# The first pair of heads in two halves of keys, a new order of the start, and the output projections on other engines

### What does this kernel compute?

```python
xn = layernorm(x)                                   # x: 1 x 2048 x 128
q, k, v = split(xn @ w_qkv.T)                       # 16 heads of 64
fenc = fourier @ w_fproj.T + b_fproj
q = q * cos + rotate_half(q) * sin + fenc           # k likewise
attn = softmax(q @ k.T * 64 ** -0.5)
attention = (attn @ v) @ w_out.T + b_out
# 8 experts, top 2, each with a capacity; hidden = silu(xn @ w_gate.T)
experts = sum(combine[:, e] * (hidden @ w_down[e].T) for e in range(8))
out = x + attention + experts
```

### What was edited?

The first pair takes its first four turns with the maximum of keys 0 to 1023 (`HALF_MAX`, `mneg_half`), and its last four with the maximum of all keys. Sums and values of the two halves are kept apart (`oT` in two column ranges, a second fold and a second `den`, named pair -1), and a factor from the difference of the two maxima (`fc`) joins them. So `me` and `mq` run once more, and the projection of the first pair has 16 matmuls instead of 8. `START` now reaches to the end of the first pair's turns. The order of the first loads is another. In pairs 0 to 6 ACT scales the projection and POOL adds it to `acc`, where DVE did both. In the last pair DVE makes two of its three additions of sums one turn later, two steps of the experts' choice move by a turn, and the result is stored in two parts.

```diff
+DVE_ADDS = {ALL - 5: ALL - 7, ALL - 4: ALL - 6, ALL - 1: ALL - 2}
+HALF = TURNS // 2
 START = [
...
-    ("rk", 0, 2), ("kk", 0, 2), ("f3", 2), ("kf", 0, 1), ("vw",), ("xt", 3), *mx_events(0, 1, 0), ("kf", 0, 2), ("xl", 3), ("kn", 0, 1),
-    ("wh", 1), *mx_events(0, 2, 0), ("ql", 0), ("rk", 0, 3), ("kk", 0, 3), ("vl",), ("f3", 3), *mx_events(0, 1, 1), ("wl", 1),
-    ("kf", 0, 3), *mx_events(0, 2, 1), ("kn", 0, 2), *mx_events(0, 3, 0), ("gx",), ("kn", 0, 3), *mx_events(0, 3, 1), ("me", 0),
-    ("kk", 1, 0), ("v", 0, 1), ("qp", 1), ("mq", 0), ("v", 0, 0),
+    ("lv", 0), ("wh", 0), ("ln", 0), ("xt", 0), ("lv", 1), ("xl", 0), ("ln", 1), ("wl", 0), ("f3", 0), ("rk", 0, 0), ("wf",),
+    ("kk", 0, 0), ("xt", 1), ("kf", 0, 0), ("fe", 0), ("qp", 0), ("f3", 1), ("qs", 0), ("xl", 1), ("fe", 1), ("f3", 2), ("lv", 2),
+    ("qh", 0), ("rk", 0, 1), ("ln", 2), ("ql", 0), ("kk", 0, 1), ("kn", 0, 0), ("lv", 3), *mx_events(0, 0, 0), ("kf", 0, 1), ("xt", 2),
+    ("kn", 0, 1), ("xl", 2), ("ln", 3), ("vw",), *mx_events(0, 1, 0), *mx_events(0, 0, 1), ("kk", 0, 2), ("xt", 3), ("rk", 0, 2), ("vl",),
+    ("xl", 3), ("f3", 3), *mx_events(0, 1, 1), ("gx",), ("kk", 0, 3), ("v", 0, 5), ("wh", 1), ("rk", 0, 3), ("kf", 0, 2), ("kf", 0, 3),
+    ("kn", 0, 2), *mx_events(0, 2, 1), ("wl", 1), ("me", -1), ("kn", 0, 3), ("qp", 1), ("kk", 1, 0), ("qs", 1), ("mq", -1),
+    *mx_events(0, 3, 1), ("S", 0), ("fe", 2), ("kk", 1, 1), ("v", 0, 3), ("qh", 1), ("v", 0, 0), *mx_events(0, 2, 0), ("S", 1),
+    ("kf", 1, 0), *mx_events(0, 3, 0), ("O", 0), ("fe", 3), ("kl", 1, 0), ("me", 0), ("wn", 2), ("wh", 2), ("S", 2), *mx_events(1, 0, 0),
+    ("v", 0, 1), ("kf", 1, 1), ("kk", 1, 2), ("mq", 0), ("v", 0, 4), ("kl", 1, 1), ("v", 0, 2), ("wl", 2), ("S", 3), *mx_events(1, 0, 1),
...
+    *mx_events(1, 2, 0), ("O", 3), ("den", -1), ("fc",), *mx_events(1, 3, 1), ("S", 7), ("wn", 3), *mx_events(1, 3, 0), ("O", 4),
+    ("me", 1), ("O", 5), ("kf", 2, 0), ("mq", 1), ("qh", 2), ("kl", 1, 3), ("kk", 2, 1), ("ql", 2),
 ]
-             ("hd",): 57, ("rank", 2): 57, ("rank", 3): 57, ("ct",): 60, ...
+             ("hd",): 57, ("rank", 2): 57, ("rank", 3): 58, ("ct",): 59, ...
@@ sync: order of the first loads
             load_tables(0)
+            load_waves(0)
+            load_tables(1)
+            load_waves(1)
             load_x(2)
-            load_waves(0)
+            load(wv_raw, wv_in, wv_here)
             load_x(3)
-            load_tables(1)
-            load(wv_raw, wv_in, wv_here)
-            load_waves(1)
...
-            load(out, result[:, :].rearrange("p (b d) -> p b d", d=D), out_there)
+            for i in range(OWN_BLOCKS):
+                sp.wait_ge(result_ready, i + 1)
+                load(out[:, i, :], result[:, D * i:D * (i + 1)], out_there)
@@ tensor
+                minus_max = mq[1] if t < HALF else mq[s]
...
+                to = slice(OWN, 2 * OWN) if p == 0 and n >= HALF else slice(0, OWN)
...
+                    count = OWN_BLOCKS * (1 if p else 2)
@@ scalar
+                elif kind == "pj" and ev[1] < PAIRS - 1:
...
+                    for i in range(OWN_BLOCKS):
+                        at = slice(D * i, D * (i + 1))
+                        ins = act.activation(parts[:, h, at], to[:, at], ACT.Identity, scale=inverse[:, i, h:h + 1])
@@ vector
+                    if ev == HALF_MAX:
+                        wait_read(dve, ev)
+                        dve.tensor_reduce(mneg_half[:, :], mparts[:, :, 0:CHUNKS // 2], AX.X, ALU.max, negate=True).then_inc(mneg_ready, 1)
...
-                elif kind == "pj":
...
+                elif ev[0:2] == ("pj", PAIRS - 1):
@@ gpsimd
+                elif kind == "pj" and ev[1] < PAIRS - 1:
...
+                    pool.tensor_tensor(acc[:, :], acc[:, :], parts[:, h, :], ALU.add).then_inc(parts_added, 1)
```

More of the change, by code:

```diff
@@ L60, in reader @@
 def reader(ev):
+    if ev[0] == "pj" and ev[1] < PAIRS - 1:
+        return "act"
     return "low" if ev == ("xt", 0) else READER[ev[0]]
@@ L180, in make_plan @@
         rows.get(t, []).sort(key=lambda ev: ev[0] != "pj" and ev not in early)
-        if t % TURNS == TURNS - 1 and t < ALL:
+        if t % TURNS == TURNS - 1 and TURNS <= t < ALL:
             order = ("mx", "me", "S")
@@ L198 @@
 assert len(set(EVENTS)) == len(EVENTS)
+HALF_MAX = [ev for ev in EVENTS if ev[0:2] == ("mx", 0) and ev[2] < CHUNKS // 2][-1]
+FIRST_MAX = [[ev for ev in EVENTS if ev[0:2] == ("mx", p)][0] for p in range(PAIRS)]
+LAST_MAX = [[ev for ev in EVENTS if ev[0:2] == ("mx", p)][-1] for p in range(PAIRS)]
+assert all(EVENTS.index(ev) > EVENTS.index(HALF_MAX) for ev in EVENTS if ev[0:2] == ("mx", 0) and ev[2] >= CHUNKS // 2)
 FILLS = [ev for ev in EVENTS if ev[0] in READER]
@@ L256, in block_kernel @@
         mwide = sb("mwide", [P, OWN_BLOCKS, P])
+        mneg_half, mround = sb("mneg_half", [P, 2 * OWN_BLOCKS]), [sb(f"mround{s}", [P, 2 * OWN_BLOCKS], F32R) for s in range(2)]
+        apart, factor, den_half, inverse_half = (sb(n, [P, OWN_BLOCKS, 2]) for n in ("apart", "factor", "den_half", "inverse_half"))
         inverse = sb("inverse", [P, OWN_BLOCKS, 2])
         o_raw = sb("o_raw", [P, OWN])
+        parts = sb("parts", [P, 2, OWN_BLOCKS * D])
         acc, result = sb("acc", [P, OWN_BLOCKS * D]), sb("result", [P, OWN_BLOCKS * D])
@@ L270, in block_kernel @@
         ahead, comb = sb("ahead", [P, OWN_BLOCKS, EXPERTS]), sb("comb", [P, OWN_BLOCKS, EXPERTS])
+        o_half, parts_half = result, hT
         x = probs[:, SLOTS // 2:SLOTS, :, :, :].rearrange("p s h j q -> p (s h j q)").rearrange("p (b d) -> p b d", d=D)
@@ L305, in block_kernel @@
         folded, o_copied = sem("folded"), sem("o_copied")
+        biased, parts_added, half_added = sem("biased"), sem("parts_added"), sem("half_added")
+        rounded, apart_ready, factor_ready, inverse_ready = sem("rounded"), sem("apart_ready"), sem("factor_ready"), sem("inverse_ready")
         logits_ready, gates_ready, mask_ready, result_ready = sem("logits_ready"), sem("gates_ready"), sem("mask_ready"), sem("result_ready")
         def slot(ev):
-            return scores_at[:, ev[1] % 2, :] if ev[0] == "xt" else ring[PLACE[ev] % RING_SLOTS]
+            if ev[0] == "xt":
+                return scores_at[:, ev[1], :] if ev[1] < 2 else oT[:, :]
+            return ring[PLACE[ev] % RING_SLOTS]
         def wait_low(eng, n):
@@ L325, in sum_count, with sums_set @@
         def sum_count(t):
-            return ADDS * (t // TURNS) + max(t % TURNS, 1)
+            if t < TURNS:
+                return t - (t > HALF) if t else 1
+            return ADDS * (t // TURNS) - 1 + max(t % TURNS, 1)
+        def sums_set(t):
+            return 1 if t < HALF else t // TURNS % 2
         def add_up(eng, t):
             p, n = divmod(t, TURNS)
-            if n == 0 or t == ALL - 1:
+            if n == 0 or t in (HALF, ALL - 1):
                 return
-            to = sums[:, p % 2, :, :, :].rearrange("p a b c -> p (a b c)")
+            to = sums[:, sums_set(t), :, :, :].rearrange("p a b c -> p (a b c)")
             new, old = (probs[:, s % SLOTS, :, :, :].rearrange("p a b c -> p (a b c)") for s in (t, t - 1))
             eng.wait_ge(exp_done, t + 1)
-            if n == 1:
-                if p >= 2:
+            fresh = n == 1 or t == HALF + 1
+            if fresh:
+                if p:
                     eng.wait_ge(filled, is_full(("den", p - 2)))
-                elif p == 0:
+                else:
                     eng.wait_ge(wvl_done, 1)
                 if p == PAIRS - 1:
-                    eng.wait_ge(summed, ADDS * p)
+                    eng.wait_ge(summed, ADDS * p - 1)
             else:
                 eng.wait_ge(summed, sum_count(t - 1))
-            eng.tensor_tensor(to, to if n > 1 else old, new, ALU.add).then_inc(summed, 1)
+            eng.tensor_tensor(to, old if fresh else to, new, ALU.add).then_inc(summed, 1)
         def fold(eng, p):
-            eng.wait_ge(summed, ADDS * (p + 1) - (p == PAIRS - 1))
+            eng.wait_ge(summed, HALF - 1 if p < 0 else ADDS * (p + 1) - 1 - (p == PAIRS - 1))
             first, second = (sums[:, p % 2, :, j, :] for j in range(TURN))
@@ L445, in scores @@
                     pe.wait_ge(q_low_done, p + 1)
+                if t == 0:
+                    for c in range(2):
+                        wait_read(pe, ("xt", c))
+                    wait_read(pe, ("mq", -1))
+                if t == HALF or p and n == 0:
                     wait_read(pe, ("mq", p))
-                if t == 0:
-                    for c in (2, 3):
-                        wait_read(pe, ("xt", c))
+                minus_max = mq[1] if t < HALF else mq[s]
                 if n % 2 == 0:
@@ L463, in scores @@
                     for h in range(2):
-                        last = mm(to[h], share[ROWS[h], 0:P], mq[s][ROWS[h], :], start=False)
+                        last = mm(to[h], share[ROWS[h], 0:P], minus_max[ROWS[h], :], start=False)
                 last.then_inc(scores_done, 1)
@@ L472, in values @@
```

(138 more changed lines are left out.)

12 lines of the change are left out of this document (4 added, 8 removed).

### What does the profiler show before the change?

The page is one execution under the profiler, slowest core; times in us unless marked ns, Lnnn a source line. Parts: engine busy times, 40 slices in busy tenths (PEclk is TensorE's granted clock), DMA queues, the critical chain, the costliest instruction groups (busy, mean ns, idle before and its releaser), DMA issues.

```text
span 283.3 us, 6276 instructions; the slowest of 8 cores (277.5 to 283.3 us)
## 1 busy us (share of the span) xinstructions
PE 261.4 (92%) x2385; PEld 194.3 (69%) x2385; DVE 222.5 (79%) x446; ACT 133.6 (47%) x240; POOL 163.7 (58%) x103
## 2 busy tenths in 40 slices
PE   8399988999899999999999999999998998798995
PEld 8386556777576767777777677767776686576553
DVE  0768686888889887988898889888888886569781
ACT  2248557455544454445444544455455535453111
POOL 0204504578766976697669766975787666530810
PEclk9759999999999999999999999999999999999999
DMA  6996003602221122113211311121111115000000
GB/s 127 260 291 212 2 1 83 160 21 50 54 67 31 37 60 47 33 27 75 46 30 32 74 43 34 36 65 42 29 29 38 39 39 186 2 0 2 0 2 20
DMA packets 10429, 17.20 MB, mean 61 GB/s; under 512 B 2486, under 2 KB 4120, under 8 KB 10144
## 3 DMA queue, kind: packets, MB, share of 16 engines
q1 hardware_dynamic: 10400, 16.81, 23.6%
HBM read 9.33 MB, written 0.13 MB: 33 GB/s over the span
## 4 chain that ended last, share of the span: by engine, by line
PE 74%; DVE 12%; issue 6%; ACT 4%; DMA 3%; SPq 1%; DVEq 0%; ACTq 0%
PE ring L428 23%; PE oT L428 21%; PE scores_at L428 21%; PE k_bank L428 9%; DVE mparts L917 5%; DMA probs<-in_x 2%; DVE k_bank L897 1%; DVE acc L961 1%; ACT probs L653 1%; ACT mwide L732 1%; DVE probs L794 1%; DMA k_turn<-k_sin 1%; ACT v L747 1%; SPq L405 1%; DVE mneg L922 0%
## 5 line engine op out<-in xcount | busy, mean ns | idle before, releaser
L345 POOL TENSOR_TENSOR sums<-sums,probs 128x1024 f32<-128x1024 f32 x45 | 107.2, 2382 | 55.6 <-ACT probs L653 43.8
L917 DVE TENSOR_REDUCE mparts<-ring 128x1 f32<-128x512 f32 x128 | 82.2, 684 | 22.6 <-PE ring L428 22.3
L653 ACT ACTIVATE probs<-scores_at 128x1024 f32<-128x1024 f32 x64 | 66.0, 1031 | 67.8 <-PE scores_at L428 67.8
L428 PE MATMUL oT<-probs,v 128*64 128x256 f32 x512 | 62.5, 385 | 0.0
L428 PEld LDWEIGHTS oT<-probs,v 128*64 128x64 f32 x512 | 33.8, 136 | 21.0 <-issue 6.6
L428 PE MATMUL scores_at<-qh,kh 64*128 64x256 f32 x256 | 42.1, 322 | 4.1 <-ACT probs L653 1.5
L428 PEld LDWEIGHTS scores_at<-qh,kh 64*128 64x128 f32 x256 | 24.6, 184 | 18.3 <-issue 15.7
L428 PE MATMUL scores_at<-qh,kl 64*128 64x256 f32 x256 | 36.6, 278 | 0.0
L428 PE MATMUL scores_at<-ql,kh 64*128 64x256 f32 x256 | 36.6, 278 | 0.0
L428 PE MATMUL scores_at<-mq,share 64*128 64x256 f32 x256 | 36.5, 277 | 0.0
L428 PE MATMUL ring<-kh,qh 64*128 64x512 f32 x128 | 29.2, 449 | 3.3 <-ACT logits L748 1.6
(11 more groups left out here) (129 smaller groups left out, 429.7 us busy)
## 6 DMA issues: line engine op xcount, KB each, us to landing
k_turn<-k_sin SPq DMA_DIRECT2D x112, 64.0 KB, 2.1
w_raw<-in_w SPq DMA_DIRECT2D x6, 192.0 KB, 2.6
probs<-in_x SPq DMA_DIRECT2D x4, 256.0 KB, 7.3
cos<-in_cos SPq DMA_DIRECT2D x4, 256.0 KB, 8.3
sin<-in_sin SPq DMA_DIRECT2D x4, 256.0 KB, 8.6
swapped<-in_swapped SPq DMA_DIRECT2D x1, 1024.0 KB, 14.4
swapped<-in_wd SPq DMA_DIRECT2D x1, 1024.0 KB, 5.3
probs<-in_four SPq DMA_DIRECT2D x4, 196.0 KB
```

The costliest lines, as they stand in the source:

```text
L345: eng.tensor_tensor(to, to if n > 1 else old, new, ALU.add).then_inc(summed, 1)
L428: return pe.matmul(o, l, r, start=start, stop=stop, skip_group_check=True)
L653: act.activation(probs[:, t % SLOTS, :, :, :].rearrange("p a b c -> p (a b c)"), scores_at[:, :, :].rearrange("p a b -> p (a b)"), ACT.Exp ...
L917: dve.tensor_reduce(mparts[:, OWN_BLOCKS * h + i_q, c:c + 1], to[:, :], AX.X, ALU.max).then_inc(emptied["dve"], 1)
```

### How long did it take before?

| | |
|---|---|
| time, median of 3 runs | 284.41 us (284.19 to 284.87) |
| profiled execution, time | 285.12 us |
| profiled execution, span of its slowest core (core 1) | 283.3 us |
| spans of the eight cores | 277.5 to 283.3 us |
| PE busy | 261.4 us, 92% of the span |
| DVE busy | 222.5 us, 79% |
| POOL busy | 163.7 us, 58% |
| ACT busy | 133.6 us, 47% |
| chain of waits: PE's share | 74% |

### What was expected?

The prediction took TensorE to bound the kernel almost everywhere. Its terms, start -1.1, middle -0.4 and last pair -0.7 us, summed to -2.2 us, from 284.4 to 282.2 us, with a range of 279.0 to 285.4 us.

### Did it help?

Change in run time: +1.8%.

The changed kernel took 291.31 us (median of 4 runs, 288.52 to 292.42) against 284.32 us before: 1.018 times as long, with a 95% interval of 1.0117 to 1.0244. The forecast was 282.2 us.

A forecast was written before the change was run, and what follows sets the result against it.

The forecast's parts named there:

- TensorE bounds the kernel, and the change can win only its idle time: Almost everywhere in the kernel: TensorE busy 55.64 of 59.76 us at the start, 165.79 of 171.61 us through pairs two to seven.
- The start nets about -1.1 us, as work is spread so that TensorE always has something to do: First keys to second pair's turns: 2.5 us of idle time and 0.5 us of half clock back, against 1.9 us added.
- 1.9 us of matmuls are added: First pair: second transposed maximum 0.68 us, second sum over the keys 0.58 us, doubled projection 0.71 us more.
- The other order may give back 0.5 us of half clock: First keys to second pair's turns: some runs at half clock, granted 0.95 on average; reordering may return 0.5 us.
- The middle gives 0.4 us: Pairs two to seven: four VectorE operations a pair go to ScalarE; 0.4 us of TensorE's 5.8 us idle time back.
- the last pair 0.7 us: Last pair: later sums, an earlier choice and a freed VectorE give back 0.7 us of TensorE's 2.7 us idle time.
- the rival fear: Seven pairs: ScalarE's scaling delays exponential and TensorE about 0.6 us each, giving 286.5 us; slower by over 0.2%: chance 0.22.

### Why was the prediction wrong?

The main cause of the slowdown is a wait that the new order of the start made, and that the forecast didn't have: 5.0 us in the traces, on the mean of the cores. The load of the third pair's weights went behind 704 KB of loads that nobody needs yet, so it was issued 1.6 us later and took 5.1 us to land instead of 2.6, and ScalarE's rounding of these weights was put straight behind it, ahead of the next exponential. ScalarE takes its operations in the order of the list: it stood 3.8 us, TensorE ran out of free result buffers (its ring slots) and stood 3.0 us, and in six of eight cores its clock then fell to half. With only the 704 KB moved five turns later, the kernel took 286.0 us beside 286.1 us for the kernel before, 0.9988 times as long; with only the rounding moved three turns later (and the low part made from it two), 285.2 us, 0.9985 times. Either edit takes away the whole loss of 1.8%, within an interval of half a per cent either way.

Point by point:

- **"TensorE bounds the kernel, and the change can win only its idle time": right.** It also means that what starves TensorE lengthens the kernel, which is what happened: 3.0 us of idle time, and the lower clock behind it.
- **"The start nets about -1.1 us, as work is spread so that TensorE always has something to do": this step failed.** I argued from what the new list contains, and didn't follow in it the engines that execute it in order; no wait of ScalarE for a load stood in the sum. Two neighbours in the diff, the issue of a load and its reader, with a heavy issue just ahead, were there to be read. The stretch from the first keys to the second pair's first scores became 5.9 us longer in the slowest core (65.7 against 59.8 us). Without the late weights the start is worth about nothing: on cores whose clock stays up throughout, the second pair's maximum is transposed at 67.8 to 68.6 us in the two repaired kernels (with the loads or the rounding moved) and at 66.8 to 69.5 us in the kernel before. The first scores don't come earlier either: on the mean of the cores they start at 40.6 us in the changed kernel and at 40.2 us before, though four of the sixteen matmuls of maxima no longer stand ahead of them. Why that wins nothing was not tried.
- **"1.9 us of matmuls are added": right in size.** (The three terms of 0.68, 0.58 and 0.71 us add up to 1.97.) Busy time in the start rose by 2.0 us, some of it at the lower clock, and by 0.95 us in the stage where the doubled projection lies. Missing was what the doubled projection asks of ScalarE: eight activations instead of four. TensorE idles 0.9 us more in that stage, 0.8 us of it in a wait for them.
- **"The other order may give back 0.5 us of half clock": wrong.** Spells of half clock in the first 41 us come in some cores of every kernel (four of eight in the profile before, seven in the changed one, six with the loads moved, and seven also with the late part alone, whose start is the old one), and the change added another of its own.
- **"The middle gives 0.4 us, the last pair 0.7 us": too small for the middle.** The late part is ScalarE scaling and GpSimd adding the projections, with the new order in the last pair. With it alone on the kernel before, the kernel took 283.7 us beside 286.1 us, 0.9868 times as long. Its trace has 2.1 us in the middle (0.72 us in the second pair's stage, about 0.27 us in each later one) and 0.8 us in the last pair. The mis-sized term is the middle, and the rival fear, that ScalarE's scaling delays exponentials by 0.6 us in every pair, isn't seen: no stage got longer. (The sum for that fear, 284.4 + 4.2 - 2.1, also takes off 2.1 us that none of its terms gives; a start that only pays for its matmuls would add 1.9 us. That the kernel got slower, as that way had it, came by another mechanism.) In the changed kernel the gain of the middle is hidden: the second pair's stage gives up 1.8 us against the late part alone, and each of the next three 0.22 us.

The account of the change can be made on the mean span of the eight cores, which varies less than the slowest core's (279.4 to 281.6 us against 281.2 to 285.3 us in the kernel with the 704 KB moved): 280.9 us for the kernel before, 278.0 us with the late part alone, 280.6 and 280.4 us for the two repaired kernels, with the loads or the rounding moved, and 285.9 us for the changed kernel in its own runs. So the late part gives 2.9 us, as its trace says. The rest of the change without the late weights, which is the halved first pair with its new start, costs 2.5 us (280.5 - 278.0). In the traces this cost lies behind the second pair's transposed maximum (210.2 against 207.7 us from there to the end): 1.8 us in the stage of the doubled projection and 0.7 us in the three stages behind it. The late weights cost 5.4 us on these spans (285.9 - 280.5), where the stage in the traces gives 5.0 us. Together that is +5.0 us beside the kernel before, the measured 1.8%. The 0.22 us in each of the three later stages arise in the traces at two points, where matmuls of a maximum start 0.1 us later behind the scores, with no wait that the profile shows; their cause stays open. A first pair in halves with an undoubled projection wasn't tried either.

Two places of the Trainium skill bear on this. The Trainium skill's "DMA: Bandwidth & Descriptors", Issuing engines are not separate DMA queues, says that transfers run on the same 16 DMA engines whoever starts them, and interleave. Here SyncE issues all these loads, so no run shows the part on several issuers; that a load is held up by others issued before it the trace shows, with 5.1 us for the 192 KB behind 704 KB and 2.6 us without. The Trainium skill's "TensorE: Matmul & The Clock Gate", HAM oscillation, says that a wait for a transfer can drop the array to its lower clock, so that the work behind the wait starts slow. TensorE waited here for a copy by ScalarE that itself stood behind a transfer, and the trace agrees in six of the eight cores, not in the other two: in the slowest core the granted clock was 0.59 in the four microseconds behind the gap, and it was 1.00 in all cores where the gap was filled with matmuls that nothing reads.

### What carries over to other kernels?

When a list of events is reordered, walk through it once for each in-order engine and each queue: a load, the issues just ahead of it, and the first engine that waits for it must be told apart, with the landing time from the trace between them. Put readers of data for later stages behind what the present stage needs, or heavy loads with slack behind light loads without. And judge a bundle by its parts: here a good part (-1.3%) stood beside parts that lost more.

### What did the runs show of the hardware?

- A gap of 2.8 to 3.2 us in TensorE was followed by half clock in six cores and not in two, with the same instructions. So the gap has a price of its own length in every core and a further one in some of them, up to 3.7 us here, and a kernel that is timed by the slowest of eight cores is likely to pay the further price too. Shorter gaps did the same: behind 1.9 us one core of the kernel before fell to 0.50, while two cores of the kernel with the late part alone stayed at 1.00 behind 2.0 us. What decides between the two the traces don't show.
- Matmuls that nothing reads held the clock at 1.00 in all eight cores (up to 1.4 us of the gap was left in three of them), and gave back 1.4 us of the stage on the mean.
- Stages without a fall of the clock mostly agree between cores to about 0.05 us, while whole spans of one kernel differ by 6 us between cores: stages between two events of the same name tell parts of a change apart that the times can't.
